# The segment lines of the router's splines, computed by VectorE instead of GpSimd

### What is the reference?

```python
def _calibrate(scores, knots, temperature):
    K = knots.shape[0]                                   # 8
    normalized = sigmoid(scores / (temperature[0] + 1e-06))
    idx_float = normalized * (K - 1)
    idx_low = clip(idx_float.astype(int32), 0, K - 2)
    t = idx_float - idx_low
    return knots[idx_low] + t * (knots[idx_low + 1] - knots[idx_low])
...
cluster_gates = _calibrate(xf @ cluster_sigs.T, knot_values, temperature)   # 8 clusters
cluster_idx = argmax(cluster_gates, axis=-1)
tile_gates = _calibrate(xf @ sigs.T, knot_values, temperature)              # 64 tiles
sel_gates = take(tile_gates.reshape(-1, 8, 8), cluster_idx)
tile_idx = cluster_idx * 8 + argmax(sel_gates, axis=-1)
```

### Which lines change?

The three instructions that make `line` move from GpSimd's `lines` into `gates_finish` on VectorE, after the wait for u7 and ahead of `step`, as three more links of its chain (15 a use in place of 12; the tile use has one fewer). `lines`, its calls in GpSimd's bodies and its two semaphores go. Operands, shapes and types stay.

```diff
-LINKS = 23
+LINKS = 29
...
             def gates_finish(i, r, dst):
...
-                n = r * 12
+                n = r * 15
                 shape = [P, NG, KNOTS]
                 dve.wait_ge(u7_ready, 2 * i + (r + 1))
+                cells = [P, NG, KNOTS - 1]
+                link(ncv.tensor_tensor(line[:, :, :], u7[:, :].unsqueeze(2).broadcast_to(cells),
+                                       const[:, C_J:C_J + KNOTS - 1].unsqueeze(1).broadcast_to(cells),
+                                       ALU.subtract), i, n + 3)
+                link(ncv.tensor_tensor(line[:, :, :], line[:, :, :], dk[:, :].unsqueeze(1).broadcast_to(cells),
+                                       ALU.mult), i, n + 4)
+                link(ncv.tensor_tensor(line[:, :, :], line[:, :, :],
+                                       vec[:, V_KNOT:V_KNOT + KNOTS - 1].unsqueeze(1).broadcast_to(cells),
+                                       ALU.add), i, n + 5)
                 link(ncv.tensor_tensor(step[:, :, :], u7[:, :].unsqueeze(2).broadcast_to(shape),
                                        const[:, C_STEP:C_STEP + KNOTS].unsqueeze(1).broadcast_to(shape),
-                                       ALU.is_ge), i, n + 3)
+                                       ALU.is_ge), i, n + 6)
                 link(ncv.tensor_tensor(cell[:, :, :], step[:, :, 0:KNOTS - 1], step[:, :, 1:KNOTS], ALU.subtract),
-                     i, n + 4)
-                dve.wait_ge(line_ready, 2 * i + (r + 1))
-                link(ncv.tensor_tensor(cell[:, :, :], cell[:, :, :], line[:, :, :], ALU.mult), i, n + 5)
+                     i, n + 7)
+                link(ncv.tensor_tensor(cell[:, :, :], cell[:, :, :], line[:, :, :], ALU.mult), i, n + 8)
...
-            def lines(i, r):
...
             def body(b):
 
-                if b >= 2:
-                    lines(b - 2, 1)
                 rotate_sin(b + 2)
-                lines(b - 1, 0)
                 split(b + 2, 0)
                 hidden(b - 1)
                 split(b + 2, 1)
...
             def body_7():
 
-                lines(5, 0)
-                lines(5, 1)
                 scale(0)
                 hidden(6)
-                lines(6, 0)
                 products(1)
...
             def last_ones():
 
-                lines(6, 1)
                 scale(1)
                 hidden(7)
                 residual_out(0)
                 residual_out(1)
-                lines(7, 0)
                 products(2)
-                lines(7, 1)
```

More of the change, by code:

```diff
@@ L223, in build @@
          prep_step, end_step, scaled, weighted, mag_ready, y_ready,
-         ex_done, gate_step, u7_ready, line_step, line_ready, sel_ready, hot_ready, hot_done, hotT_ready, got_done, got_copied, hid_ready, gelu_done, prod_ready, comp_ready, tanh_done,
+         ex_done, gate_step, u7_ready, sel_ready, hot_ready, hot_done, hotT_ready, got_done, got_copied, hid_ready, gelu_done, prod_ready, comp_ready, tanh_done,
          stat3, mv3, ln3, r03, nw3, yn_ready, centred, beta_in, out_ready, last_ready) = [sem(n) for n in (
@@ L235, in build @@
             "prep_step end_step scaled weighted mag_ready y_ready "
-            "ex_done gate_step u7_ready line_step line_ready sel_ready hot_ready hot_done hotT_ready "
+            "ex_done gate_step u7_ready sel_ready hot_ready hot_done hotT_ready "
             "got_done got_copied hid_ready gelu_done prod_ready comp_ready tanh_done "
@@ L1348, in gates_finish @@
-                link(ncv.tensor_reduce(gate[:, :], cell[:, :, :], axis=AX.X, op=ALU.add), i, n + 6)
+                     i, n + 7)
+                link(ncv.tensor_tensor(cell[:, :, :], cell[:, :, :], line[:, :, :], ALU.mult), i, n + 8)
+                link(ncv.tensor_reduce(gate[:, :], cell[:, :, :], axis=AX.X, op=ALU.add), i, n + 9)
                 g3, e3, p3, d3 = (a[:, :].rearrange("p (t c) -> p t c", c=NCL) for a in (gate, eq, pref, dst))
                 each = best[:, :].unsqueeze(2).broadcast_to([P, TT, NCL])
-                link(ncv.tensor_reduce(best[:, :], g3, axis=AX.X, op=ALU.max), i, n + 7)
@@ L1352, in gates_finish @@
-                link(ncv.tensor_tensor(e3, g3, each, ALU.is_ge), i, n + 8)
+                link(ncv.tensor_reduce(best[:, :], g3, axis=AX.X, op=ALU.max), i, n + 10)
+                link(ncv.tensor_tensor(e3, g3, each, ALU.is_ge), i, n + 11)
                 link(ncv.tensor_tensor(p3, e3, const[:, C_PREF:C_PREF + 8].unsqueeze(1).broadcast_to([P, TT, NCL]),
-                                       ALU.mult), i, n + 9)
-                link(ncv.tensor_reduce(best[:, :], p3, axis=AX.X, op=ALU.max), i, n + 10)
@@ L1356, in gates_finish @@
-                link(ncv.tensor_tensor(d3, p3, each, ALU.is_equal), i, n + 11)
+                                       ALU.mult), i, n + 12)
+                link(ncv.tensor_reduce(best[:, :], p3, axis=AX.X, op=ALU.max), i, n + 13)
+                link(ncv.tensor_tensor(d3, p3, each, ALU.is_equal), i, n + 14)
             def choose_cluster(i):
@@ L1363, in choose_cluster @@
                 link(ncv.tensor_tensor(s4, sc[:, :, NCL:NCL + NTILE].rearrange("p t (c a) -> p t a c", c=NCL),
-                                       c3.unsqueeze(2).broadcast_to([P, TT, TPC, NCL]), ALU.mult), i, 12)
+                                       c3.unsqueeze(2).broadcast_to([P, TT, TPC, NCL]), ALU.mult), i, 15)
                 ncv.tensor_reduce(sel[:, :].rearrange("p (t a) -> p t a", a=TPC), s4, axis=AX.X, op=ALU.add)\
@@ L1806, in body_6 @@
                 add_beta(0)
-                lines(4, 1)
                 products(0)
```

### Where does the old version spend its time?

The page is one execution under the profiler, slowest core; times in us unless marked ns, Lnnn a source line. Parts: engine busy times, 40 slices in busy tenths (PEclk is TensorE's granted clock), DMA queues, the critical chain, the costliest instruction groups (busy, mean ns, idle before and its releaser), DMA issues.

```text
span 333.7 us, 6731 instructions
## 1 busy us (share of the span) xinstructions
PE 258.7 (78%) x2368; PEld 117.4 (35%) x2368; DVE 255.4 (77%) x869; ACT 249.7 (75%) x435; POOL 102.6 (31%) x106
## 2 busy tenths in 40 slices
PE   0652199999998999999999999998798998940020
PEld 0321033244334444445444344544233444520010
DVE  1878864753989798889879888673947998969876
ACT  1252298997996999899889989997979787182850
POOL 4000302231234032505323250439165245226300
PEclk9995569999999999999999999997979999985555
DMA  5605545236215313432451162135121000004022
GB/s 144 198 4 176 149 132 186 76 116 202 64 51 189 96 49 94 161 89 62 155 156 48 49 202 83 49 108 178 48 57 41 1 2 2 0 1 127 0 63 63
DMA packets 37031, 30.65 MB, mean 92 GB/s; under 512 B 3584, under 2 KB 36992, under 8 KB 36992
## 3 DMA queue, kind: packets, MB, share of 16 engines
q1 hardware_dynamic: 36480, 29.57, 29.2%
q10 hardware_dynamic: 512, 0.59, 0.6%
HBM read 15.46 MB, written 14.68 MB: 90 GB/s over the span
## 4 chain that ended last, share of the span: by engine, by line
PE 52%; DVE 21%; ACT 18%; issue 4%; DMA 3%; POOL 1%; DVEq 0%; SPq 0%; ACTq 0%
PE psO L484 16%; PE psS L452 9%; ACT pt L786 8%; PE psA L402 6%; PE psC L384 4%; PE psA L552 3%; PE psS L466 3%; PE psC L518 2%; PE psA L384 2%; PE psC L504 2%; DVE rest L1246 2%; ACT parts L779 2%; DVE oT L1288 2%; DMA xs<-x 2%; ACT xf L840 1%
## 5 line engine op out<-in xcount | busy, mean ns | idle before, releaser
L786 ACT ACTIVATE pt<-psS 128x1024 f32<-128x1024 f32 x160 | 158.7, 1029 | 14.5 <-PE psS L466 14.3
L484 PE MATMUL psO<-pt,vaug 128*32 128x512 f32 (+3 forms) x1024 | 96.7, 452 | 0.0
L452 PE MATMUL psS<-stq,stk 48*128 48x256 bf16 (+3 forms) x512 | 66.8, 309 | 15.8 <-DMA stk<-stacks 10.6
L1708 POOL TENSOR_TENSOR sine<-zn,swt 128x512 f32<-128x512 f32 x14 | 21.8, 1574 | 102.5 <-DVE zn L1209 102.5
L452 PEld LDWEIGHTS psS<-stq,stk 48*128 48x128 bf16 x512 | 19.9, 95 | 78.4 <-ACT pt L786 35.2
L466 PE MATMUL psS<-sooner_b,later_b 64*128 64x256 bf16 (+1 forms) x320 | 44.2, 256 | 0.0
L484 PEld LDWEIGHTS psO<-pt,vaug 128*32 128x32 f32 x1024 | 20.6, 108 | 26.8 <-issue 26.3
L1716 POOL TENSOR_TENSOR parts<-rest,parts 128x512 bf16<-128x512 f32 x14 | 16.2, 1161 | 40.9 <-DVE parts L1250 40.9
L402 PE MATMUL psA<-wqkv,xnT 128*128 128x384 f32 x52 | 23.9, 543 | 1.9 <-DVE xnT L1187 1.7
L384 PE MATMUL psA<-const,hot 128*128 128x128 f32 x16 | 3.7, 315 | 20.4 <-DVE hot L1375 20.4
L1724 POOL TENSOR_TENSOR line<-u,const 128x224 f32<-128x224 f32 x16 | 9.2, 573 | 32.6 <-DVE u L1333 32.6
(11 more groups left out here) (180 smaller groups left out, 507.4 us busy)
## 6 DMA issues: line engine op xcount, KB each, us to landing
stacks<-parts SPq DMA_DIRECT2D x16, 384.0 KB, 2.6
stq<-stacks SPq DMA_DIRECT2D x64, 96.0 KB, 2.2
stk<-stacks SPq DMA_DIRECT2D x62, 96.0 KB, 2.3
stacks<-parts SPq DMA_DIRECT2D x16, 256.0 KB, 2.9
xs<-x SPq DMA_DIRECT2D x8, 256.0 KB, 4.7
stacks<-parts SPq DMA_DIRECT2D x16, 128.0 KB, 2.5
out<-xs SPq DMA_DIRECT2D x7, 256.0 KB, 2.4
out<-xs SPq DMA_DIRECT2D x2, 128.0 KB, 1.9
```

The costliest lines, as they stand in the source:

```text
L452: nc.tensor.matmul(bank[:, at:at + T - kb * P], stk[64 * hh:64 * hh + depth, j, gg, kb * P:(kb + 1) * P], stq[64 * hh:64 * hh + depth, j, ...
L484: ins = nc.tensor.matmul(psO[32 * c:32 * c + VW, m % 2, kb * P:T], vaug[:, b % 3, kb, at:at + VW], pt[:, j % 2, u * SW + off:u * SW + off ...
L786: nc.scalar.activation(pt[:, j % 2, s * SW:(s + 1) * SW], psS[:, (j * SLOTS + s) % 2, :], ACT.Exp).then_inc(exp_done, 1)
L1708: ins = ncg.tensor_tensor(b4[:, :, :, a:a + half], z4[:, :, :, c:c + half], sw[:, :, :, a:a + half].broadcast_to([P, 2 * TT, H, half]), AL ...
```

### What were the times without the change?

| | |
|---|---|
| time, median of 3 runs (lowest to highest) | 334.7 us (331.65 to 336.04) |
| profiled execution: its time / its span | 335.47 us / 333.7 us |
| busy, TensorE matmul | 258.7 us (78%) |
| busy, VectorE | 255.4 us (77%) |
| busy, ScalarE | 249.7 us (75%) |
| busy, GpSimd | 102.6 us (31%) |
| chain that ended last, shares | PE 52%, DVE 21%, ACT 18%, issue 4%, DMA 3%, POOL 1% |
| `line` on GpSimd, 16 uses: median of the three instructions | 573, 682 and 652 ns |
| VectorE waits for `line` | 6.8 us in 11 of 16 uses |

### What was predicted before the run?

The prediction took TensorE as the limit in the middle and VectorE's serial chain after 300 us. It summed 2.5 us for two chain uses, 0.4 for one late use and 0.5 for small delays: +3.4, 338 us, range 333.5 to 342.

### Did it help?

Change in run time: +2.9%.

The changed kernel took 344.66 us (median of 4 runs, 340.97 to 345.41) against 334.49 us (4 runs, 331.65 to 336.04): a ratio of 1.0292, 95% interval 1.0191 to 1.0393. In microseconds that is the ratio less 1, times 334.49: +9.8 (6.4 to 13.1). The profiled execution's span grew from 333.7 to 342.9 us.

A forecast was written before the change was run, and what follows sets the result against it.

The forecast's parts named there:

- The price of a link: Each line instruction added to VectorE's chain was priced at 0.42 us, gap of 0.03 us included; a use at 1.26 us.
- the two uses that the prediction counted in full: Uses with steps at 256.90 and 308.15 us, on the chain setting the end, neither after a wait: 2.5 us.
- The net price of a late use: Where VectorE had waited for GpSimd's lines, a use costs net 0.36 us; 0.4 us added for one early on.
- most of the other 13 uses hide behind TensorE: In the middle, where TensorE is full, most remaining uses cost nothing; 0.5 us estimated for small delays.
- The last late use, (7,1): The late use at 314 us should hide behind ScalarE's normalisation, adding nothing.
- The strongest way to the other side: Ended waits, unstretched VectorE neighbours (about 3.3 us over 11 late uses) and earlier rotations cancel added links: 333 us.

### Why was the prediction wrong?

The forecast was 338 us, +3.4 us, with 342 us as the upper bound; the kernel took 344.66 us, +9.8 us (6.4 to 13.1). Below, (b, r) is the use of the spline by batch b, r = 0 for the cluster choice and r = 1 for the tile choice, and the chain of before is the chain that ended last in the kernel before.

- **The price of a link was right.** It was put at 0.42 us, 1.26 us for a use; the three instructions take 1.27 us on VectorE. With the lines of only (5,0) and (7,0) on VectorE, the two uses that the prediction counted in full, the kernel lost 2.6 us (1.1 to 4.0), where 2.5 us were forecast.
- **The net price of a late use was right, its place was not.** 0.36 us were forecast for a use whose lines GpSimd had finished late, so that VectorE no longer waits for them; the trace shows 0.37 to 0.41 us. But only one such use was put on the path. With the nine uses up to (4,0) alone on VectorE the loss was 1.5 us (0.2 to 2.8), by the trace 0.37 us in each of four batches.
- **The step that failed: "most of the other 13 uses hide behind TensorE", for 0.5 us.** They did not. It was read from a busy share, 39.82 of 40 us, and from the chain of before. But TensorE takes its work in order, and that order holds waits for VectorE. Transposes of the heads need VectorE's `rest`, which follows the cluster choice: behind (0,0), (1,0), (2,0) and (3,0) their weight load stood 1.58, 0.40, 0.39 and 0.40 us for it in the changed kernel, where it had stood 1.19 us behind (0,0) and not at all behind the others. Behind (4,1) the weight load for the transposes of `hot`, the chosen tile, stood 1.37 us, where it had been 0.20. The chain of before shows which path was longest, not by how much; the next one was about as long. From 232 to 258 us VectorE was busy 17.59 of 26 us before the change, so the use (4,1) comes through by TensorE's wait for `hot`, which had no time to spare, and not because VectorE was full; from 258 to 284 us VectorE was busy 23.81 of 26 us, a stretch that the prediction didn't look at. With the lines of (4,1) and (5,1) alone on VectorE, neither of them on that chain, the kernel lost 5.8 us (3.6 to 8.0). The weight load of `hot`, before and then after, and the windows of VectorE's load before (the third busy time):

```profile
241.23 0.20 PEld L384 LDWEIGHTS psA<-const,hot 128*128 128x128 f32 x2 [0.20 <-DVE hot L1375]
```
```profile
244.87 0.20 PEld L384 LDWEIGHTS psA<-const,hot 128*128 128x128 f32 x2 [1.37 <-DVE hot L1383]
```
```profile
232.00:258.00 26.00, 23.21 (x237) 8.95 (x236) 17.59 (x70) 22.09 (x30) 13.41 (x10) 0.93 0.17 48
258.00:284.00 26.00, 23.78 (x241) 11.82 (x241) 23.81 (x95) 20.65 (x32) 10.11 (x13) 1.00 0.01 2
```

- **The largest single surprise was what such a delay sets off.** Of those 5.8 us the added links are 2.1. They put VectorE's next cluster choice, (6,0), beside two multiplications of GpSimd (`products`), which in the kernel before began only after that choice's `hot_c` step; two steps of VectorE were stretched by 1.2 us together, TensorE stood 2.57 us in place of 0.81 ahead of the transposes behind the last copy of attention's values, and its granted clock fell to 0.50 for the matmuls behind, which made the residual of the last batch 2.4 us later. In the changed kernel the same happens, at 1.10 us of stretch and 0.7 us at the residual. With the full change and the products held back until that choice was done, no step was stretched, the clock stayed at 1.00 there, and 1.5 us of the loss were gone by that residual in the trace; the kernel's loss was 6.1 us (3.8 to 8.4), an interval that overlaps that of the change.
- **The last late use, (7,1), did hide behind ScalarE's normalisation**, as forecast: from u7 of (7,1) to the end the changed kernel took no longer than before.
- **The strongest way to the other side rested on a gain that isn't there.** It was that freeing VectorE of the waits for GpSimd and of the stretched steps would pay for the links. With 15 of the 16 computations of the lines left out altogether the kernel took 334.40 against 333.21 us (ratio 0.9996 to 1.0058): those waits and that stretch had cost nothing.

The main cause, then: VectorE's added instructions, which come through at the end in most uses from (4,1) on and in one use a batch ahead of it. With the seven uses from (4,1) on alone on VectorE the loss was 8.0 us (6.6 to 9.4), with the nine ahead of them 1.5 us; together 9.5, of the 9.8 of the change. The changed kernel's trace has 8.22 us from the first use to the end, by the starts of VectorE's instructions: 6.96 are net added time on VectorE (1.48 in the middle, then 1.27, 1.28, 0.86, 0.37, 0.53 and 1.17 at (4,1) to (7,0)), 1.10 the steps stretched beside GpSimd, 0.67 the last residual's wait behind TensorE's lower clock, less 0.51 given back at waits. These terms add up along VectorE's timeline and are not what each use would cost alone: with the lines of (6,0) alone or (6,1) alone on VectorE the time didn't move (ratios 0.9992, 0.9956 to 1.0028, and 0.9993, 0.9956 to 1.0030).

Open: TensorE's granted clock also fell near 244 us, in all five profiles whose VectorE had the lines of (4,1), and in only two of the six others, the kernel before among them. Whether the later `hot` makes this likelier was not tried; each fall there is worth about 1.3 us, so it may be part of the gap between 8.2 us in the trace and 9.8 us in the times.

### What carries over to other kernels?

A busy TensorE isn't slack for the others: where it takes its work in order and waits in between for VectorE, see how close to zero each of those waits is before calling added VectorE time hidden, and look at every stretch, not only at the fullest and the last. Work that one engine waits for may still be free where it is, and cost time elsewhere: 6.8 us of waiting for GpSimd were worth nothing here, and ending them cost 9.8 us. Ask also what a shifted stage will meet: 2.1 us of added links cost 5.8 us (3.6 to 8.0) where they slid VectorE's steps beside GpSimd's.

### What did the runs show of the hardware?

A small VectorE operation on two SBUF inputs that began just behind a GpSimd one waited it out: with (4,1) and (5,1) alone on VectorE, the `hot_c` step of the cluster choice (6,0), 0.19 us alone, began 0.05 us behind a 0.87 us GpSimd product and took 0.87 us. The other way round, with only (6,0) on VectorE, a VectorE step of 0.63 us began 0.05 us ahead of the product, kept its 0.63 us, and the product took 1.27 us. The reduction (0.42 us) and the steps that read PSUM kept their lengths beside the products. The Trainium skill, page SBUF — State Buffer, section "Who interferes with whom", says that a two-input VectorE operation on SBUF and a GpSimd operation that reads SBUF exclude each other, that the one that issues first holds the ports, and that reductions don't take part. These rows agree. Two others show less than a whole wait: a step of 0.63 us that began 0.13 us behind a 0.87 us product took 1.14 us, 0.51 us more where 0.74 us of the product were left, and in the kernel before a product that began 0.19 us ahead of such a step's end kept its 0.88 us.

TensorE's granted clock stayed at 1.00 in the stage behind VectorE's last copy of attention's values out of PSUM (psO) where TensorE had stood 0.81, 1.06 or 1.81 us ahead of it, in seven profiles, and fell to 0.50 where it had stood 2.57 or 2.87 us, in four; the transposes there took 1.11 us in place of 0.66 when the fall came in time for them. The Trainium skill, page TensorE: Matmul & The Clock Gate, section "What's actually happening", has two levels, 2.4 and 1.2 GHz; 1.00 and 0.50 are these two, and a window with a value between them holds both.

The clock also differs from execution to execution where the program is the same. Near 230 us it fell to 0.50 in five profiles, the kernel before and the changed kernel among them, and stayed at 1.00 in six; from u7 of (4,1) to the residual of batch 5, across that point, VectorE took 7.1 us in the five and 5.55 us in the six. Up to 274 us the kernel with only (6,0) on VectorE does what the kernel before does, yet near 244 us its clock stayed at 1.00 where the kernel before fell to 0.50, and between u7 of (5,0) and the next copy of psO it was 1.32 us quicker. In one set of 19 runs the spans of the kernel before went from 329.4 us at a mean clock of 0.917 to 333.9 us at 0.900.
